# Folding the mixing weights into wv, and taking the context product a batch ahead

## The diff under test

ctx times wo of batch 0 is multiplied before the loop, and that of batch b + 1 in turn b. M is transposed, multiplied with wv into `wm`, copied, and `attend` multiplies `wm` by the copied context product. The host lays wv out transposed. Row transposes go between the two halves of `project`; logits precede the value work, and prefix follows `attend`. Loads of x and ctx of batches 2 and 3, and their statistics, are issued earlier.

```diff
-            def ctx_wo(b):
-                pe.wait_ge(s_corr, 2 * b + 2)
-                for c in range(DC):
...
-            def value_wo(b):
+            def ctx_wo(b, c, halves=range(2)):
+                if b:
+                    pe.wait_ge(s_corr, 2 * b)
+                elif c == 1:
+                    pe.wait_ge(s_b1t, 1)
+                for half in halves:
+                    for k in range(2):
+                        last = mm(ps[:, INV + c, half * D:(half + 1) * D],
+                                  cs[:, b % 2, 2 * half + k, c * P:(c + 1) * P], wo_s[:, k, :],
+                                  start=(k == 0), stop=(k == 1))
+                if half == 1:
+                    last.then_inc(s_cwo, 1)
+            def transpose_mix(b):
+                if b + 1 < B:
+                    pe.wait_ge(s_kev, 2 * b + 4)
+                pe.wait_ge(s_mix, b + 1)
+                for k in range(DC):
+                    last = nc.tensor.transpose(ps[:, ATT, k * P:(k + 1) * P], mix[:, k, :], ident)
+                last.then_inc(s_mt, 1)
+            def mixed_wv(b):
                 if b + 1 < B:
                     pe.wait_ge(s_prod, 2 * b + 4)
+                pe.wait_ge(s_mtc, b + 1)
+                for d in range(DC):
+                    for c in range(DC):
+                        last = mm(ps[:, ATT + 1, (d * DC + c) * P:(d * DC + c + 1) * P], wv_s[:, c, d * P:(d + 1) * P],
+                                  mixt[:, c, :], start=True, stop=True)
+                last.then_inc(s_wm, 1)
+            def attend(b, d):
+                pe.wait_ge(s_wmc, b + 1)
+                pe.wait_ge(s_cwoc, 2 * b + d + 1)
                 for c in range(DC):
-                    if c == 1:
-                        pe.wait_ge(s_mix, b + 1)
...
-                    for d in range(DC):
-                        pe.wait_ge(s_cwoc, 2 * b + d + 1)
-                        last = mm(ps[:, ATT + c, :], wv_s[:, d, c * P:(c + 1) * P],
-                                  cwo[:, d, :, :].rearrange("p a n -> p (a n)"), start=(d == 0), stop=(d == DC - 1))
-                    last.then_inc(s_vwo, 1)
-            def attend(b):
-                pe.wait_ge(s_mtc, b + 1)
-                for c in range(DC):
-                    pe.wait_ge(s_vwoc, 2 * b + c + 1)
-                    last = mm(ps[:, ATT + c, :], mixt[:, c, :], vwo[:, c, :, :].rearrange("p a n -> p (a n)"),
-                              start=True, stop=True)
+                    last = mm(ps[:, ATT + c, :], wm[:, d, c, :], cwo[:, d, :, :].rearrange("p a n -> p (a n)"),
+                              start=(d == 0), stop=(d == DC - 1))
                 last.then_inc(s_att, 1)
...
-            inverse(0, (0,))
-            pe.wait_ge(s_b1t, 1)
-            inverse(0, (1,))
             pe.wait_ge(s_wvo, 32)
+            ctx_wo(0, 0)
+            ctx_wo(0, 1)
+            inverse(0)
             pe.wait_ge(s_wr, 32)
             for b in range(B):
-                if b + 1 < B:
-                    project(b + 1)
+                if b == 0:
+                    project(1)
+                    ctx_wo(1, 0)
+                    transpose_mix(0)
+                    ctx_wo(1, 1, (0,))
+                    mixed_wv(0)
+                    ctx_wo(1, 1, (1,))
+                elif b + 1 < B:
+                    project(b + 1, (0,))
+                    transpose_xhat(b - 1)
+                    project(b + 1, (1,))
+                    logits(b - 1)
+                    transpose_mix(b)
+                    ctx_wo(b + 1, 0)
+                    mixed_wv(b)
+                    ctx_wo(b + 1, 1)
                 else:
                     unmoved(0)
-                    unmoved(1)
-                if b:
                     transpose_xhat(b - 1)
-                ctx_wo(b)
-                if b:
+                    unmoved(1, range(0, 2))
                     logits(b - 1)
-                value_wo(b)
+                    transpose_mix(b)
+                    unmoved(1, range(2, 5))
+                    mixed_wv(b)
+                    unmoved(1, range(5, HC))
+                attend(b, 0)
+                attend(b, 1)
                 if b:
                     prefix(b - 1)
-                attend(b)
```

More of the change, by code:

```diff
@@ L152, in xattn_ffn_kernel @@
         cwo = place("ctx_wo", [P, DC, 2, D])
-        vwo = place("value_wo", [P, DC, 2, D])
+        wm = place("mixed_wv", [P, DC, DC, P])
+        at[0] += DC * D * 4
         b1rows = place("b1rows", [E * HC, P])
@@ L230, in xattn_ffn_kernel @@
             ("inverse_ready", "even_copied", "corr_ready", "neg_max_ready", "exp6_ready", "mix_ready")]
-        s_cwo, s_cwoc, s_vwo, s_vwoc, s_mt, s_mtc, s_att, s_x1 = [sem(n) for n in
-            ("ctx_wo_ready", "ctx_wo_copied", "value_wo_ready", "value_wo_copied", "mix_transposed", "mix_t_copied",
+        s_cwo, s_cwoc, s_wm, s_wmc, s_mt, s_mtc, s_att, s_x1 = [sem(n) for n in
+            ("ctx_wo_ready", "ctx_wo_copied", "mixed_wv_ready", "mixed_wv_copied", "mix_transposed", "mix_t_copied",
              "att_ready", "x1_ready")]
@@ L314, in _ @@
             load_residual(1)
+            load_x(2)
             sp.wait_ge(s_blank, 2)
@@ L329, in load_tile @@
                 sp.dma_start(xg[:, r, 0:n, :], rows[bass.ds(a, n * P), :].rearrange("(s p) c -> p s c", p=P)).then_inc(s_xg[r], 16)
+            load_x(3)
+            load_ctx(2)
+            load_ctx(3)
             for b in range(B - 1):
-                if b + 2 < B:
-                    load_x(b + 2)
-                    load_ctx(b + 2)
                 x1_out(b)
@@ L434, in _ @@
             cross_spectrum(0)
+            rsqrt(2, mv, vare, rstd, nmr, s_mv, s_rstd, s_xn)
             for b in range(B):
@@ L437, in _ @@
                     cross_spectrum(b + 1)
+                if b == 0:
+                    rsqrt(3, mv, vare, rstd, nmr, s_mv, s_rstd, s_xn)
                 if b + 2 < B:
-                    rsqrt(b + 2, mv, vare, rstd, nmr, s_mv, s_rstd, s_xn)
-                    if b + 2 != 2:
-                        fold_ctx(b + 2)
                     load_w1(b + 2)
                 rsqrt(b, mv2, vare2, rstd2, nmr2, s_mv2, s_rstd2, s_xhat)
+                if b == 0:
+                    fold_ctx(3)
                 if b:
@@ L519, in split_w2, with copy_k @@
                 nc_act(w2hi[:, e, h:h + 2, :], w2stage[:, k % 2, :, :], ACT.Copy).then_inc(s_w2hi, 1)
-            def copy_k(b):
-                for eo in range(2):
+            def copy_k(b, eos=range(2)):
+                for eo in eos:
                     act.wait_ge(s_kq, 4 * b + 2 * eo + 1)
@@ L540, in exp_top, with copy_ctx_wo, copy_mixed_wv @@
                 last.then_inc(s_exp6, 1)
-            def copy_ctx_wo(b):
-                for c in range(DC):
-                    act.wait_ge(s_cwo, 2 * b + c + 1)
-                    if b:
[L546 to L551, removed]
-                    if b:
-                        act.wait_ge(s_att, b)
-                    nc_act(vwo[:, c, :, :], ps[:, ATT + c, :], ACT.Copy).then_inc(s_vwoc, 1)
+            def copy_ctx_wo(b, c):
+                act.wait_ge(s_cwo, 2 * b + c + 1)
+                if b:
+                    act.wait_ge(s_att, 2 * (b - 1) + c + 1)
+                nc_act(cwo[:, c, :, :], ps[:, INV + c, :], ACT.Copy).then_inc(s_cwoc, 1)
             def copy_mix(b):
                 act.wait_ge(s_mt, b + 1)
-                nc_act(mixt[:, :, :], ps[:, INV, 0:D], ACT.Copy).then_inc(s_mtc, 1)
+                if b:
+                    act.wait_ge(s_wm, b)
+                nc_act(mixt[:, :, :], ps[:, ATT, 0:D], ACT.Copy).then_inc(s_mtc, 1)
+            def copy_mixed_wv(b):
+                act.wait_ge(s_wm, b + 1)
+                if b:
+                    act.wait_ge(s_att, 2 * b)
+                nc_act(wm[:, :, :, :], ps[:, ATT + 1, :], ACT.Copy).then_inc(s_wmc, 1)
             def norm_x1(b):
@@ L641, in _ @@
             nc_act(b1t[:, :, :], ps[:, INV + 1, 0:E * HC], ACT.Copy).then_inc(s_b1t, 1)
+            copy_ctx_wo(0, 0)
+            copy_ctx_wo(0, 1)
             evens_copy(0)
             exp_top(0)
+            norm_x(2)
             for b in range(B):
                 if b + 1 < B:
-                    copy_k(b + 1)
+                    copy_k(b + 1, (0,))
+                    if b:
+                        copy_xhat(b - 1)
+                    copy_k(b + 1, (1,))
                 if b == B - 1:
@@ L649, in _ @@
                     split_w2(4 * b)
-                    copy_ctx_wo(b)
                     act.wait_ge(s_w1, 16 * E)
@@ L657, in _ @@
                     split_w2(4 * b)
-                if 0 < b < B - 1:
-                    copy_xhat(b - 1)
                 if b == 0:
@@ L664, in _ @@
                     nc_act(gamhi[:, :], gam[:, :], ACT.Copy).then_inc(s_gamhi, 1)
-                if b < B - 1:
-                    copy_ctx_wo(b)
-                split_w2(4 * b + 1)
[L668 to L672, removed]
+                copy_mix(b)
+                copy_mixed_wv(b)
```

(44 more changed lines are left out.)

## The computation

```python
Q = (layernorm(x) @ wq); K = (ctx @ wk); V = (ctx @ wv)     # heads: 16 x 16 features
corr = irfft(rfft(Q) * conj(rfft(K)), n=512)                # along the sequence
top_vals, top_idx = top_k(corr, 6); w = softmax(top_vals)
out = sum_i w[..., i] * V[(t - top_idx[..., i]) % 16]       # mixes a head's 16 features
x = x + out @ wo
# then: x + ffn(layernorm(x)), 4 experts, top 2 of them for each row, hidden 1024
```

## The kernel as it stood

| | |
|---|---|
| time, median of 3 runs | 364.92 us (364.73 to 365.32) |
| the profiled execution's own time | 365.66 us |
| its span in the trace | 363.6 us |
| TensorE busy | 343.1 us (94%) |
| VectorE, ScalarE, GpSimd busy | 252.2 (69%), 217.3 (60%), 169.0 us (46%) |
| chain that ended last | TensorE 76%, DMA 6%, VectorE 5%, GpSimd 4% |
| TensorE clock granted | 0.99 |

### Profiler output for the unedited kernel

The page is one execution under the profiler, slowest core; times in us unless marked ns, Lnnn a source line. Parts: engine busy times, 40 slices in busy tenths (PEclk is TensorE's granted clock), DMA queues, the critical chain, the costliest instruction groups (busy, mean ns, idle before and its releaser), DMA issues.

```text
span 363.6 us, 8196 instructions
## 1 busy us (share of the span) xinstructions
PE 343.1 (94%) x2463; PEld 319.5 (88%) x2464; DVE 252.2 (69%) x657; ACT 217.3 (60%) x438; POOL 169.0 (46%) x216
## 2 busy tenths in 40 slices
PE   7899999999989989999989999999999999999970
PEld 7798778778869689999988999999999999999960
DVE  4565788869799868979966665666656665567850
ACT  1432557456425557999387678667866686655450
POOL 3490611655817327178665424532454235424751
PEclk9999999999999999999999999999999999999996
DMA  8963354443523463173253233312331233112210
GB/s 279 387 202 108 102 188 163 130 131 153 183 86 111 136 194 105 47 206 61 47 119 60 16 58 58 48 16 50 58 53 16 42 44 41 30 17 31 29 14 0
DMA packets 25820, 34.70 MB, mean 95 GB/s; under 512 B 2976, under 2 KB 22336, under 8 KB 25792
## 3 DMA queue, kind: packets, MB, share of 16 engines
q0 software_dynamic: 7664, 12.67, 17.3%
q1 hardware_dynamic: 13776, 17.48, 15.2%
q10 hardware_dynamic: 4352, 4.20, 3.9%
HBM read 22.17 MB, written 12.56 MB: 96 GB/s over the span
## 4 chain that ended last, share of the span: by engine, by line
PE 76%; DMA 6%; DVE 5%; POOL 4%; issue 4%; ACT 1%; SPq 1%; DVEq 0%; ACTq 0%; POOLq 0%
PE banks L1421 8%; PE banks L1402 8%; PE banks L1420 8%; PE banks L1422 8%; PE banks L1403 8%; PE banks L1404 8%; PE banks L1230 8%; PE banks L1205 3%; PE banks L1253 3%; PE banks L1378 2%; PE banks L1399 2%; PE banks L1400 2%; DMA row_shift<-in_L_ffn_b 2%; POOL rows_by_expert L418 1%; DMA ctx_ring<-in_ctx 1%
## 5 line engine op out<-in xcount | busy, mean ns | idle before, releaser
L1420 PE MATMUL banks<-w2hi,hidden_hi 128*128 x280 | 78.9, 282 | 0.5 <-DVE hidden_lo L992 0.3
L1421 PE MATMUL banks<-w2lo,hidden_hi 128*128 x280 | 79.1, 283 | 0.0
L1422 PE MATMUL banks<-w2hi,hidden_lo 128*128 x280 | 79.1, 282 | 0.0
L1402 PE MATMUL banks<-xhat_hi,w1hi 128*128 128x256 f32 x256 | 73.8, 288 | 2.2 <-DVE rank L858 1.3
L992 DVE TENSOR_TENSOR hidden_lo<-hidden,hidden_hi 128x512 fp32r<-128x512 f32 (+1 forms) x76 | 48.6, 653 | 39.0 <-ACT hidden_hi L610 39.0
L1403 PE MATMUL banks<-xhat_lo,w1hi 128*128 128x256 f32 x256 | 72.4, 283 | 0.0
L1404 PE MATMUL banks<-xhat_hi,w1lo 128*128 128x256 f32 x256 | 72.4, 283 | 0.0
L455 POOL TENSOR_TENSOR y_gated<-y_shifted,gates_tile 128x256 f32<-128x256 f32 x35 | 31.9, 911 | 78.6 <-DVE y_shifted L1014 76.5
L464 POOL DMA_INDIRECT out<-y_gated,tokens_tile x35 | 57.4, 1641 | 15.7 <-issue 15.7
L623 ACT ACTIVATE hidden<-banks,b_tile 128x256 f32<-128x256 f32 x128 | 53.3, 467 | 17.1 <-PE banks L1404 16.7
L1420 PEld LDWEIGHTS banks<-w2hi,hidden_hi 128*128 128x128 f32 x280 | 53.2, 190 | 1.0 <-issue 1.0
(11 more groups left out here) (218 smaller groups left out, 646.1 us busy)
## 6 DMA issues: line engine op xcount, KB each, us to landing
rows_in<-rows_by_expert SPq DMA_DIRECT2D x16, 261.0 KB, 3.7
w1raw<-in_L_ffn_w POOLq DMA_DIRECT2D x4, 1024.0 KB, 6.6
w_stage<-in_L_ffn_w ACTq DMA_DIRECT2D x16, 256.0 KB, 3.0
x_ring<-in_x SPq DMA_DIRECT2D x4, 512.0 KB, 5.4
ctx_ring<-in_ctx SPq DMA_DIRECT2D x4, 512.0 KB, 4.7
residual_ring<-in_x SPq DMA_DIRECT2D x4, 512.0 KB, 7.9
out<-residual_ring SPq DMA_DIRECT2D x4, 512.0 KB, 2.6
rows_by_expert<-blank_row SPq DMA_DIRECT2D x6, 261.0 KB, 4.7
```

The lines of the kernel that those rows point to most:

```text
L1402: mm(dst, w1hi[:, r, c, w], xhi[:, r, c, :], start=(c == 0), stop=False)
L1420: mm(dst, hh, whi, start=(h == 0), stop=False)
L1421: mm(dst, hh, wlo, start=False, stop=False)
L1422: last = mm(dst, hl, whi, start=False, stop=(h == HC - 1))
```

## Measured

The edit cost 2.7% of the run time.

| | before | after |
|---|---|---|
| time, median | 364.83 us (364.66 to 365.32) | 374.72 us (374.06 to 375.45) |
| ratio to before, 95% interval | 1 | 1.0269 (1.0243 to 1.0295) |
| span of the profiled execution | 363.6 us | 373.6 us |
| TensorE busy | 343.1 us | 346.5 us |
| mean granted TensorE clock | 0.990 | 0.967 |

The change made the kernel 9.9 us slower.

The account below looks back on a forecast made before the run. The prediction took TensorE to bound the kernel where the change acts, with the expert rows' chain of waits behind it; savings would be lost in that wait, so 364.92 + 0.9 gave about 365.8 us, range 363.2 to 367.8.

Parts of the forecast that it names:

- The side: Whole kernel: predicted slower than before, with a chance of 0.47 for slower by over 0.2%.
- TensorE saves 0.9 us per batch: TensorE, each batch: four 128-column products replace two 512-column ones, 0.9 us less per batch, some 3.7 us in all.
- both gaps close: TensorE's gaps of 0.52 and 1.06 us would close, as logits and context load come earlier: 1.6 us.
- the path to the scatter of batch 1 becomes 0.9 us longer: Up to that scatter, TensorE gains 3.46 and 2.6 us of work, loses 3.6 and 1.6: 0.9 us later.
- TensorE then idles before the expert rows, and these set the end: Ahead of the up-projection: TensorE idles longer before rows loaded after the scatter, losing the saved work; 0.9 us later.
- The sum: Whole kernel: 364.92 us plus 0.9 us of later scatter, about 365.8 us.
- The way to the faster side: Up-projection: rows or b2 arrive early enough, so 3.7 and 1.6 us come through, near 359.7 us; faster by over 0.2%: 0.25.

## Looking back

### Why the prediction was wrong

The forecast was 365.8 us, 0.9 us slower; it was 374.7 us. The side was right, but the loss was eleven times as large, and most of it came by waits that the forecast did not have.

The main cause: the change put new waits in order into the chain over ScalarE and VectorE that leads to the first expert tile, and in the idle time that TensorE had by these waits its clock fell to half. With TensorE's waits filled by unused matmuls, so that the clock stayed up, the kernel still took 372.5 us, 1.9% more than before. With a second buffer for the context product, its batch-3 part returned to the last turn, and the mix copied ahead of the split of w1, but nothing filled, it took 371.1 us, 1.8% more. With both it took 365.7 us, 0.3% more, the new products kept. So of the 9.8 us of loss by the ratios 8.8 are found, and neither part carries it alone: the clock is worth 2.7 us and the chain 6.1 if the waits are filled first, 5.7 and 3.2 if the chain is mended first.

- **That TensorE saves 0.9 us per batch and both gaps close:** held at full clock. The mixed weights took 0.89 us and the attend 3.45 us, and the gaps ahead of `front` of batch 3 and ahead of the prefix of batch 1 were gone.
- **That the path to the scatter of batch 1 becomes 0.9 us longer:** this step failed. The last piece of that scatter started 6.7 us later (127.22 against 120.56 us). The sum counted TensorE's own work back to back, and took VectorE's and ScalarE's order as it stood. TensorE alone came to the prefix of batch 1 4.9 us later (107.22 against 102.37 us): it had waited 0.67 and 1.14 us for normalised rows of batches 0 and 1, and done a part at half clock (half a context product in 3.27 us for 1.89). With a second buffer for the context product it came there at 104.37 us. Behind the prefix, the attention of batch 2, on whose statistics that scatter waits, lost another 1.8 us and was added 6.6 us later in all (112.41 against 105.77 us). ScalarE's copies of the next context product wait for `attend`, since there is one buffer, and two w2 splits and the exponential that routing needs stand behind them; VectorE sat idle for 6.19 us. With the second buffer the attention was added at 107.66 us, 1.9 us later than before. The Trainium skill, "TensorE: Matmul & The Clock Gate", section "Architectural detail: the array is 16× 32×32, not 1× 128×128", says that ScalarE and VectorE take their instructions strictly in order. The trace agrees: the first w2 split ran at 107.97 us, directly behind the second of these copies.
- **That TensorE then idles before the expert rows, and these set the end:** failed in place and size. TensorE idled 5.52 us before the attention rows of batch 2. With the second buffer this wait was 3.56 us, and with the 3.46 us of context product of batch 3 back in that turn as well it was gone. And the end was set no longer by the expert rows or b2, whose loads were issued at 130.86 and 132.49 us and for which TensorE did not wait, but by batch 3. ScalarE copied its mix at 129.18 us, behind the tile table and the split of w1, and mixed weights, copy and the whole attend (3.59 us) had to follow before the up-projection at 141.00 us. Before, an attend of 1.98 us stood there. With the product back in that turn and the mix first (clock kept up), the up-projection started at 132.13 us.
- **The clock** was not in the sum. In the 5.52 us of idle time the granted clock fell to 0.50, where it stayed until 131 us, and mixed weights took 1.74 us for 0.89. Moving the bias products that the change had dealt out over the last turn back into that wait made things worse (377.3 us): the gaps reopened later, and the attend took 6.28 us for 3.59.
- **The way to the faster side**, that rows and b2 would not hold the up-projection: it did start without a wait for either, but later than before, for the reasons above.

Still open: what is left at 1.0027 cannot be told from zero, how much is clock and how much chain depends on the order in which they are taken away, and the part of the second buffer against that of the last turn is known to about 1.5 us.

### What to carry to other kernels

When a product is taken a step ahead, ask first which buffer its copy goes into: with one buffer, the copy waits for the reader of the step before, and everything behind it in that engine's order waits too. Before moving work that fills a wait, look for what TensorE does in the place that it leaves. When a path is summed, put in the waits for other engines as well as the engine's own work. And where the runs of one kernel spread with the granted clock, fill the waits with unused matmuls before comparing edits: here the steps of the chain showed only then.

### What the hardware showed beyond that

The clock fell also behind short waits. In the kernel after, a wait of 0.67 us and sixteen records of 4-column logits (2.04 us) stood ahead of a context product half that took 3.27 us where 1.89 is usual. The granted clock stood at 0.50 from 70 to 72 us. It did not fall there each time: in the execution with the bias products of the last turn moved, which is the same up to there, the clock was 1.00 from 66 to 72 us, against a mean of 0.78 here. The timeline of PE of the kernel after:

```profile
67.68 2.04 PE L1316 MATMUL banks<-wr_s,xhat_t 128*128 128x4 f32 x16 [0.67 <-ACT xhat_t L503]
...
70.03 3.27 PE L1262 MATMUL banks<-wo_s,ctx_ring 128*128 128x256 f32 x8
```

With a second buffer, the context product of batch 3 back in the last turn and its mix copied first, and nothing filled, a wait of 1.36 us and the same logits were followed by mixed weights that took 1.91 us for 1.05, with the clock at 0.50 from 121 to 123 us; the timeline of PE of that run:

```profile
117.11 1.95 PE L1329 MATMUL banks<-wr_s,xhat_t 128*128 128x4 f32 x16 [1.36 <-ACT xhat_t L509]
...
120.22 1.91 PE L1297 MATMUL banks<-mix_t,wv_s 128*128 128x128 f32 x8
```

With matmuls of constants, of no use to the result, in TensorE's waits, the clock stood at 1.00 from 114 to 132 us, although TensorE's own work still had to wait for its data; the spread of the change's runs went from 1.4 to 0.3 us.
